# First attention: transposes paired in even slots, odd slots in four column groups

### Which function is being tuned?

```python
nq = _rms(x @ w_cq, g_qnorm)
q = concat([nq @ w_dq_nope, rope(nq @ w_dq_rope)])        # 16 heads of 96
ckv = _rms(x @ w_ckv, g_kvnorm)
k1, v1 = ..., ckv @ w_dv                                  # keys and values from latents
ks, vs = ..., sel @ w_selv                                # 32 selected tokens
kw, vw = ..., x @ w_winv                                  # keys and values of all tokens
a1 = _attn(q, k1, v1, causal=True)
a2 = _attn(q, ks, vs, causal=False)
a3 = _attn(q, kw, vw, causal=True)
out = g[:, 0] * a1 + g[:, 1] * a2 + g[:, 2] * a3
return out.reshape(B, T, N_HEAD * V_HEAD) @ w_proj
```

### What does the change do?

Even slots transpose two units, the even one of four slots before and the odd one of three slots before; odd slots transpose none, and both copies out of PSUM go to the even slots. In odd slots the projections are issued as four matmuls on 32 columns each (`groups`), and so is the first matmul of `values` in every slot where it occurs.

```diff
@@ -1030,12 +1030,11 @@
                             p2_probs(t, t.P2_PROBS.index(s))
                         if s == t.ADD_Y and t.follows and t.mode != "drain":
                             add_y(t.b - 1)
-                        if t.stage(s, LAG):
-                            u, of = t.stage(s, LAG)
-                            if u % 2 == 0:
-                                dve.wait_ge(pT_full, of.unit(u))
-                                dve.wait_ge(o_full, pT_unused(u, of))
-                                evacuate(nc.vector.tensor_copy, u).then_inc(evac_even, 1)
+                        if s % 2 == 0 and t.stage(s, LAG + 1):
+                            u, of = t.stage(s, LAG + 1)
+                            dve.wait_ge(pT_full, of.unit(u))
+                            dve.wait_ge(o_full, pT_unused(u, of))
+                            evacuate(nc.vector.tensor_copy, u).then_inc(evac_even, 1)
 
                 turns(dve, body)
 
@@ -1140,12 +1139,11 @@
                             i = t.P2_EXP.index(s)
                             act.wait_ge(s2_ready, 2 * t.b + i + 1)
                             nc.scalar.activation(p2[:, i, :], p2[:, i, :], ACT.Exp).then_inc(e2_ready, 1)
-                        if t.stage(s, LAG):
+                        if s % 2 == 0 and t.stage(s, LAG):
                             u, of = t.stage(s, LAG)
-                            if u % 2 == 1:
-                                act.wait_ge(pT_full, of.unit(u))
-                                act.wait_ge(o_full, pT_unused(u, of))
-                                evacuate(nc.scalar.copy, u).then_inc(evac_odd, 1)
+                            act.wait_ge(pT_full, of.unit(u))
+                            act.wait_ge(o_full, pT_unused(u, of))
+                            evacuate(nc.scalar.copy, u).then_inc(evac_odd, 1)
                         if t.values_group(s):
                             k, of = t.values_group(s)
                             act.wait_ge(o_full, 4 * of.b + k + 1)
@@ -1163,7 +1161,12 @@
                 def mm(out, lhsT, rhs, start=True, stop=True):
                     return nc.tensor.matmul(out, lhsT, rhs, start=start, stop=stop, skip_group_check=True)
 
-                def task(n, t):
+                def groups(out, lhsT, rhs, start=True, stop=True):
+                    for j in range(4):
+                        last = mm(out[32 * j:32 * j + 32], lhsT[:, 32 * j:32 * j + 32], rhs, start, stop)
+                    return last
+
+                def task(n, t, wide):
                     bank = psM[:, t.bank(n), :]
                     for by, count in bank_emptied(n, t):
                         pe.wait_ge(by, count)
@@ -1171,7 +1174,7 @@
                     xTv = g["xT_all"][:, T * t.b:T * t.b + T] if t.attends else None
                     if n == "tok":
                         for i in range(2):
-                            last = mm(bank[:, 192 * i:192 * i + 192], xT[:, 128 * i:128 * i + 128], w_tok[:])
+                            last = wide(bank[:, 192 * i:192 * i + 192], xT[:, 128 * i:128 * i + 128], w_tok[:])
                     if n == "trq":
                         pe.wait_ge(latents_ready, t.pb + 1)
                         for i in range(2):
@@ -1184,19 +1187,19 @@
                     if n[:4] == "qrot":
                         pe.wait_ge(nqT_ready, t.pb + 1)
                         for half in range(2):
-                            last = mm(bank[:, T * half:T * half + T], w_q[:, 1 + half, int(n[-1]), :], nqT[:])
+                            last = wide(bank[:, T * half:T * half + T], w_q[:, 1 + half, int(n[-1]), :], nqT[:])
                     if n[:2] == "qn":
                         for i, part in enumerate((0, 3)):
-                            last = mm(bank[:, T * i:T * i + T], w_q[:, part, int(n[-1]), :], nqT[:])
+                            last = wide(bank[:, T * i:T * i + T], w_q[:, part, int(n[-1]), :], nqT[:])
                     if n[:4] == "krot":
                         for half in range(2):
-                            last = mm(bank[:, T * half:T * half + T], w_k[:, 1 + half, int(n[-1]), :], xT)
+                            last = wide(bank[:, T * half:T * half + T], w_k[:, 1 + half, int(n[-1]), :], xT)
                     if n[:2] == "kn":
                         for i in range(2):
-                            last = mm(bank[:, T * i:T * i + T], w_k[:, 0, int(n[-2]) + i, :], xT)
+                            last = wide(bank[:, T * i:T * i + T], w_k[:, 0, int(n[-2]) + i, :], xT)
                     if n[:2] == "v_":
                         a, i = int(n[2]), int(n[3])
-                        last = mm(bank, xTv[:, 128 * i:128 * i + 128], w_val[:, a, :])
+                        last = wide(bank, xTv[:, 128 * i:128 * i + 128], w_val[:, a, :])
                     if n in ("s2_01", "s2_23"):
                         pe.wait_ge(q_loaded[int(n[-2]) // 2], 16 * Q_DMAS * (t.b + 1))
                         if n == "s2_01":
@@ -1223,7 +1226,7 @@
                         pe.wait_ge(o_ready, 4 * t.b)
                         for i in range(2):
                             for k in range(4):
-                                last = mm(bank[:, C * i:C * i + C], oT[:, k, 128 * i:128 * i + 128], w_out[:, k, :], k == 0, k == 3)
+                                last = wide(bank[:, C * i:C * i + C], oT[:, k, 128 * i:128 * i + 128], w_out[:, k, :], k == 0, k == 3)
                     last.then_inc(misc_full, 1)
 
                 def scores(u, t):
@@ -1267,7 +1270,7 @@
                     pe.wait_ge(vsd_loaded, 64 * (t.b + 1))
                     pe.wait_ge(o_ready, 4 * t.b + k)
                     out = psO[:, k % 2, :]
-                    mm(out, vsd[:, k, :], p2T[:, k, :], True, False)
+                    groups(out, vsd[:, k, :], p2T[:, k, :], True, False)
                     for a in range(2):
                         for tile in range(2):
                             for j in range(4):
@@ -1283,9 +1286,11 @@
                         if t.attends:
                             scores(s, t)
                         for n in t.tasks(s):
-                            task(n, t)
-                        if t.stage(s, LAG):
-                            transposes(*t.stage(s, LAG))
+                            task(n, t, mm if s % 2 == 0 else groups)
+                        if s % 2 == 0:
+                            for lag in (LAG + 1, LAG):
+                                if t.stage(s, lag):
+                                    transposes(*t.stage(s, lag))
                         if t.values_group(s):
                             values(*t.values_group(s))
```

### Where does the old version spend its time?

One profiled execution on the slowest core, in us unless ns is written; L12 is line 12 of the kernel. 1 busy time (PEld: TensorE's weight loads), 2 busy tenths in 40 slices (PEclk: granted clock), 3 DMA queues, 4 the chain that ended last, 5 costly groups with the idle time before them and its releaser, 6 DMA issues. The chain is left out here.

```text
span 1665.8 us, 42333 instructions
## 1 busy us (share of the span) xinstructions
PE 1562.1 (94%) x14348; PEld 995.9 (60%) x14348; DVE 1169.6 (70%) x5053; ACT 1015.4 (61%) x3690; POOL 751.1 (45%) x949
## 2 busy tenths in 40 slices
PE   6699999999999999999999999887499997899997
PEld 4456656656656656656656655554387775566664
DVE  6577777777777777777777777554667785666665
ACT  2276777777777777777777776621777774233331
POOL 2645545545555555555555555300646764100101
PEclk9999999999999999999999999959789999999999
DMA  5532222222222222222222222276000000000000
GB/s 173 144 77 70 53 71 71 52 71 72 52 71 71 53 71 70 53 71 70 54 71 68 55 71 68 81 270 221 1 2 3 2 2 1 7 7 7 14 7 13
DMA packets 77895, 102.64 MB, mean 62 GB/s; under 512 B 27081, under 2 KB 35826, under 8 KB 77170
## 3 DMA queue, kind: packets, MB, share of 16 engines
q1 hardware_dynamic: 77298, 99.42, 22.1%
q10 hardware_dynamic: 384, 0.52, 0.1%
HBM read 34.34 MB, written 6.82 MB: 25 GB/s over the span
## 5 line engine op out<-in xcount | busy, mean ns | idle before, releaser
L1129 ACT ACTIVATE at_p<-at_p,at_nm 128x256 f32<-128x256 f32 (+7 forms) x1024 | 414.8, 408 | 213.0 <-DVE at_nm L1012 210.7
L867 POOL TENSOR_TENSOR at_p<-at_p,at_rz 128x512 f32<-128x512 f32 (+4 forms) x384 | 331.2, 863 | 335.8 <-DVE at_rz L1019 335.5
L1012 DVE CUSTOM_DVE_ANT_0 at_p<-at_psS,at_e_mask 128x256 f32<-128x256 f32 (+7 forms) x1024 | 261.7, 302 | 107.7 <-PE at_psS L1164 105.4
L1164 PE MATMUL at_psS<-at_kk,at_qT 128*32 128x512 f32 (+7 forms) x4096 | 327.6, 415 | 2.4 <-issue 0.6
L1258 PEld LDWEIGHTS at_psT<-main_ident,at_p 128*128 128x128 f32 x1536 | 181.1, 140 | 98.6 <-issue 73.3
L1258 PE MATMUL at_psT<-main_ident,at_p 128*128 128x128 f32 x1536 | 236.5, 276 | 1.0 <-POOL at_p L867 1.0
L887 POOL TENSOR_TENSOR main_spare<-at_rc,at_rsn 128x512 f32<-128x512 f32 x128 | 162.9, 1273 | 108.7 <-DVE at_rsn L932 108.6
L1129 ACT ACTIVATION_READ_ACCUMULATOR at_p<-at_p,at_nm 128x1 f32 x1024 | 194.2, 190 | 0.0
L2378 ACT ACTIVATE moe_s<-moe_ps,moe_e_b 128x512 f32<-128x512 f32 x80 | 55.0, 687 | 164.9 <-PE moe_ps L2538 164.9
L2538 PE MATMUL moe_ps<-main_xT_all,moe_e_w 128*128 128x512 f32 x320 | 151.9, 606 | 0.0
L1164 PE MATMUL at_psM<-at_nqT,l_w_q 96*128 96x256 f32 x512 | 140.7, 404 | 3.8 <-ACT main_spare L1080 3.1
(11 more groups left out here) (337 smaller groups left out, 2832.9 us busy)
## 6 DMA issues: line engine op xcount, KB each, us to landing
at_qT<-main_spare SPq DMA_DIRECT2D x504, 64.0 KB, 2.0
at_kk<-main_spare SPq DMA_DIRECT2D x384, 64.0 KB, 2.0
ffn_w<-w SPq DMA_DIRECT2D x10, 1024.0 KB, 12.8
main_spare<-w SPq DMA_DIRECT2D x6, 1024.0 KB, 6.7
ks_dram<-l_pT SPq DMA_DIRECT2D x12, 256.0 KB, 4.2
at_ksb<-ks_dram SPq DMA_DIRECT2D x16, 192.0 KB, 2.7
main_resid<-x SPq DMA_DIRECT2D x8, 256.0 KB, 5.9
main_at_qk<-w_bias SPq DMA_DIRECT2D x1, 2048.0 KB, 13.2
```

The lines of the kernel that those rows point to most:

```text
L867: nc.gpsimd.tensor_tensor(pv, pv, rz[:, r, 0:n_].unsqueeze(2).to_broadcast([128, n_, w]), ALU.mult).then_inc(norm_ready, 1)
L1012: nc.vector.tensor_tensor_reduce(p[:, s % P_RING, of_p], psS[:, s % 2, of_bank], mask[:, 256 - w:256], -1.0, FLT_MAX, ALU.add, ALU.min, nm ...
L1129: last = nc.scalar.activation(seg, seg, ACT.Exp, bias=nm[:, r, i:i + 1], scale=-1.0, accum_out=z[:, r, i:i + 1])
L1164: return nc.tensor.matmul(out, lhsT, rhs, start=start, stop=stop, skip_group_check=True)
```

### What were the times without the change?

| | before |
|---|---|
| time, median of 3 | 1666.47 us |
| profiled execution: its time, its span | 1667.57 us, 1665.8 us |
| busy in the whole span: TensorE, VectorE, ScalarE, GpSimd | 94%, 70%, 61%, 45% |
| busy between 600 and 660 us, within the first attention: TensorE, VectorE, ScalarE, GpSimd | 59.91, 44.93, 43.43, 32.70 us |
| granted TensorE clock in that stretch | 1.00 |
| four transposes of a unit (L1258), each | 1536 in all, 276 ns |
| VectorE's copy of a transposed even unit (L748) | 128 in all with 512 columns, 685 ns |

### What was predicted before the run?

TensorE was taken to bound the first attention. 1666.5 us less 50 for round trips plus 8 given back made near 1624, and a little more gain for projections made 1621 us, between 1600 and 1643.

### Faster or slower?

The kernel now needs 2.8% less time.

The changed kernel took 1623.8 us (median of 4 runs, 1619.6 to 1627.4) against 1668.08 us (4 runs, 1660.89 to 1676.27): a ratio of 0.9724, 95% interval 0.9699 to 0.9749. That is 44.3 us less by the medians.

The account below looks back on a forecast made before the run.

Parts of the forecast that it names:

- The limit: First attention, sixteen batches: TensorE limits, busy 59.91 of 60.00 us, so shortening its row of work shortens the kernel.
- The feared wait of TensorE for the copies of transposed banks: In 120 of 192 even slots TensorE waits 0.69 us: 82 us against 42 gained, about 1706 us; slower at 0.03.
- The main cause: On TensorE, changing between whole-array and four-group matmuls costs time; removing these trips from odd slots saves about 50 us.
- The size of a trip: On TensorE, one round trip costs 0.26 us: 0.12 after scores, 0.05 and 0.09 around a set of four transposes.
- 3 us in all were added for the projections: Projections that now follow grouped work without a change add a little gain: 1621 us instead of near 1624.
- The number of trips: Every odd slot loses its trip: 12 slots in 16 batches, 192 trips or about 50 us, all on TensorE.
- What is given back: Slot 23 holds scores alone; the next batch's scores wait for VectorE's latent keys: up to 8 us in 16 batches.
- The split: In odd slots, split projections stream as long as before, four groups side by side; nothing allowed for fourfold instructions.

### Why the prediction came out right, and which terms were off

Forecast were 1621 us, measured 1623.8. The cause that was named is the one that the runs show. That the number came so near is partly luck: the price of a round trip was forecast too low and the number of trips that pay too high, and the two errors all but cancelled.

**The limit.** It was said that TensorE bounds the first attention, so that what shortens its row of work shortens the kernel. It held. From pair to pair of slots (an odd slot and the even one behind it) TensorE's work became 2.76 us shorter per batch, 44.2 us in 16 batches, and the kernel lost 44.3 us; some of that agreement is chance, since the rest of the program varied by up to 5 us between the profiled executions. TensorE was busy for 59.29 of 60 us afterwards. The feared wait of TensorE for the copies of transposed banks did not appear between 200 and 1000 us; VectorE had 47.27 us of work in 60.

**The main cause.** TensorE lost time each time that it went from matmuls on four column groups ("grouped") to matmuls on the whole array and back. The change takes both steps out of the odd slots. This is shown by its halves: pairing the transposes with the projections left whole gained 7.1 us, grouping the projections with the transposes left in place gained 6.2 us, and both together 44.3 us. With the pairing alone, three pairs whose odd slot then holds no whole-array work kept their 0.29 us, and the seven with a projection in it were as long as before. At each such change the first weight load started with its matmul, within 0.01 us, where it ran 0.10 to 0.22 us ahead between whole-array matmuls, and the first matmul behind the change to the whole array lasted longer (0.70 us against 0.59 for a projection's second). That the load which isn't ahead is what costs the time is read from this and was not varied by itself.

**The size of a trip.** 0.26 us was forecast for a trip to the whole array and back, added up from three differences between neighbouring starts. It measured 0.28 to 0.29 us in pairs without a projection in the odd slot and 0.33 to 0.34 in pairs with one. The first whole-array work behind grouped scores is dearer by 0.05 us if it is a set of transposes, by 0.10 if it is a projection; the price took 0.05 for all, and 3 us in all were added for the projections. Grouping the projections alone gained this 0.05 us in each of the seven pairs, 5.6 us in 16 batches. The other 0.02 us is in the next slot's grouped scores, which the forecast left out: those of slot 14 took 0.89 us to the next start behind transposes and 0.87 behind a grouped projection.

**The number of trips.** 192 trips, 12 in each of 16 batches, were to pay: about 50 us. Ten of 12 paid, 3.22 us per batch or 51.5 us. The trip of slot 23 paid nothing, because that slot ends with a wait (next point). The other one, of slot 5, was overlooked: slots 5 and 6 together took 3.68 us before and 3.70 after. The key projection of slot 6 now comes so early that it waits for VectorE's rotation of the latent keys, which still reads the bank that this projection will write. In the kernel after, the view of waits between 200 and 1000 us has this row (engine, tile waiting, what it waited for, us in total, times, longest), which that of the kernel before does not show:

```profile
PEld at_psM L1162 <- DVE at_krt L916: 3.7, 13, 0.3
```

On TensorE that projection starts 0.46 us after the transposes ahead of it (575.03 and 575.49 us), not 0.26 (598.19 and 598.45 in the kernel before), and it then takes 0.97 us, not 0.87: 0.30 us, as much as the trip was worth. It is read from the traces; no run took this wait away alone.

**What is given back.** Up to 8 us were allowed for the scores of the next batch, which wait for the latent keys once no transposes cover that wait (0.53 us in 16 batches would be 8.5). It measured 0.44 us per batch, 7.0 us. With unit 20 transposed in slot 23 again, behind that slot's scores, slots 23 and 0 together went from 3.21 back to 2.77 us, and the kernel took 1618.7 us (the difference of 5.1 us to the changed kernel is within the intervals of the two; the traces are what separates them). Slot 23 lasted 1.19 us without transposes and 1.20 with them. So the change didn't make that slot longer: it moved work out of a wait that remained, into a slot where it costs its full time.

**The split.** It was assumed that four matmuls of 32 columns stream for as long as one of 128. It held: a 512-column projection took 0.86 us either way, where the work ahead of it was of its own kind.

### What carries over to other kernels?

Count on TensorE how often work on column groups and work on the whole array alternate, and price a round trip from neighbouring starts of the timeline; then remove all whole-array work from a stretch at once, since here one projection left there kept the whole price (0.00 to 0.01 us gained in those pairs, against 0.33 to 0.34). In this kernel splitting a projection into four column groups cost nothing that shows (0.86 us for 512 columns either way). Before moving work out of a slot, look what ends that slot: the four transposes beneath a wait for VectorE were free there and cost 0.44 us per batch in their new place.

### What did the runs show of the hardware?

- The price of a change depends on its direction and on what follows it. A 320-column grouped product reached the next start after 0.56 us with grouped work behind it and 0.68 with whole-array work; then the first whole-array work took 0.10 us longer if it was a projection and 0.05 if it was a set of transposes. Four transposes with grouped scores behind them took 0.53 us to the next start, and 0.44 with whole-array work behind them.
- 1920 more matmul instructions (16268 against 14348) cost no time that shows: the pairs with split projections came out shorter by a whole trip.
- Grouped work on 96 rows behind grouped work on 128 rows is no change in this sense: 0.57 us to the next start (577.42 to 577.99) for the same scores that a grouped projection on 128 rows followed after 0.56 (591.85 to 592.41).
